# A perceiver block's self attention re-laid: x1 turned by TensorE with a centred weight, swaps as products, scores and attend on 32-row tiles

## What was changed

x_b (x plus the bias) and its centred form x_c are made on VectorE in the loop of the cross attention, and so is a centred copy of Wo. TensorE then adds up x1 (from x_b and the projection) in one bank, and the turned, centred x1 in two others, which ScalarE and VectorE copy out; the statistics read the bank of x1. GpSimd exchanges neighbouring columns of Wk and Wq in the loop, and the swapped k and q come as products of their own, so that rope has no shuffle; each of its multiplications and sums covers 256 columns. A key block holds two heads instead of eight and is written by ScalarE alone. The scores are 32 products on tiles of 32 rows, and the rows of the causal mask come in the same way. The value products are two sets of 32 on tiles of 32 x 32, one head each, so that ScalarE's copy already has the right heads. The rows of the second Wo are reordered on the host to fit. Of the `warm` calls of this stage 3, 2, 1, 1 and 6 matmuls go, and one of 5 becomes 3.

```diff
-        rope_bank = {"k0": sbk[0], "k1": sbk[1], "q0": sbk[2], "q1": kv[0]}
+        side_bank = {"k": kvb[:, 0:D], "ks": kvb[:, D:2 * D], "q": obk[:, 0:D], "qs": tb[1][:, 0:D]}
         other_bank, xin_bank = kv, (sbk[:2], tb)
-        v2_bank, score, attended = tb[1], (kv[1], obk), sbk[:2]
+        v2_bank, inverse_bank = tb[1], sbk[:2]
         hid_bank = (kv[0], kv[1], sbk[2], obk)
-        proj2_bank = tb[0]
+        proj2_bank = sbk[2]
...
-            warm(tb[0], 3)
+            pe.wait_ge(*dve_x("x_c"))
+            for c in range(C):
+                mm(tb[c][:, 0:P], x_c[:, c * P:(c + 1) * P], ident, start=True, stop=False)
+            mm(sbk[2][:, 0:D], ident, x_b[:], start=True, stop=False)
             pe.wait_ge(d_late, 16)
+            pe.wait_ge(*dve_x("wo_c1"))
             for j in range(C):
                 pe.wait_ge(*dve_a(f"att{j}"))
-                m = mm(sbk[2][:, 0:D], att[:, j], wo[:, j], start=(j == 0), stop=(j == C - 1))
+                for c in range(C):
+                    m = mm(tb[c][:, 0:P], wo_c[:, j, c * P:(c + 1) * P], att[:, j], start=False, stop=(j == C - 1))
+                    if j == C - 1:
+                        m.then_inc(pe_e.sem, 1)
+                m = mm(sbk[2][:, 0:D], att[:, j], wo[:, j], start=False, stop=(j == C - 1))
             m.then_inc(pe_e.sem, 1)
-            warm(sbk[0], 2)
-            pe.wait_ge(*dve_a("x1"))
...
             pe.wait_ge(*act_xT("x2"))
             pe.wait_ge(*dve_xT("x2"))
-            for n, c in kinds:
-                if (n, c) == ("q", 0):
+            for n, (w, side) in enumerate(((wks, "k"), (wqs, "q"))):
+                for z in range(2):
+                    if z:
+                        pe.wait_ge(*pool_w(f"exchanged{side}1"))
+                        w = exchanged[:, n]
+                    for c in range(C):
+                        m = product(side_bank[side + "s" * z][:, c * P:(c + 1) * P],
+                                    [(w[:, j, c * P:(c + 1) * P], xT2[:, j]) for j in range(C)])
+                    m.then_inc(pe_p.sem, 1)
+                if n == 0:
                     pe.wait_ge(*pool_i("ones"))
                     pe.wait_ge(*dve_n[1]("diagonal"))
                     mm(tb[0][:, 0:P], ones[:], diagonal[:], start=True, stop=True).then_inc(pe_p.sem, 1)
-                w = wks if n == "k" else wqs
-                product(rope_bank[name(n, c)][:, 0:P], [(w[:, j, c * P:(c + 1) * P], xT2[:, j]) for j in range(C)]
-                        ).then_inc(pe_p.sem, 1)
+            pe.wait_ge(d_cst, 16)
+            pe.wait_ge(*act_x("x1"))
+            for r in range(NQ):
+                rows32 = slice(Q * r, Q * (r + 1))
+                for b in range(B):
+                    mm(sbk[r][S * b:S * (b + 1), 0:4 * S], ident[rows32, rows32], over(k_("causal")[rows32], 4, 1), start=True, stop=False)
+            pe.wait_ge(*dve_p("sumq"))
+            pe.wait_ge(*act_p("kblk1"))
+            for f in range(2):
+                for c in range(C):
+                    for r in (2 * f, 2 * f + 1):
+                        rows32 = slice(Q * r, Q * (r + 1))
+                        for b in range(B):
+                            m = mm(sbk[r][S * b:S * (b + 1), c * 2 * S:(c + 1) * 2 * S], roped[rows32, 1, c, S * b:S * (b + 1)],
+                                   kblk[rows32, c, b].rearrange("p h k -> p (h k)"), start=False, stop=(c == C - 1))
+                m.then_inc(pe_ss.sem, 1)
             product(v2_bank[:, 0:D], [(xT2[:, j], wvs[:, j]) for j in range(C)]).then_inc(pe_p.sem, 1)
-            pe.wait_ge(*pool_w("causal8"))
-            for c in range(C):
-                for b in range(B):
-                    mm(score[c][S * b:S * (b + 1), 0:8 * S], ident[:, 0:S], causal8[:], start=True, stop=False)
             pe.wait_ge(*dve_d("sin"))
-            warm(tb[0], 5)
-            def self_scores(c):
...
+            warm(tb[0], 3)
+            def self_attend(f):
+                pe.wait_ge(*dve_s(f"pT{f}"))
+                if f:
+                    pe.wait_ge(*act_s("att0"))
+                for h in range(2):
+                    for t in range(NQ):
+                        r, c = 2 * f + t // C, t % C
+                        dims = slice(c * P + Q * r, c * P + Q * (r + 1))
+                        for b in range(B):
+                            keys32 = slice(S * b, S * (b + 1))
+                            m = mm(rest[b][Q * t:Q * (t + 1), f * S:(f + 1) * S], vz[keys32, h, dims], pT2[keys32, f, 2 * t + h],
+                                   start=(h == 0), stop=(h == 1))
                 m.then_inc(pe_ss.sem, 1)
-            def self_attend(c):
-                pe.wait_ge(*dve_s(f"pT{c}"))
...
+            def inverse_sums(c):
+                pe.wait_ge(*act_s(f"rep{c}"))
+                mm(inverse_bank[c][:, 0:P], ri_rep[:, c].rearrange("p h d -> p (h d)"), ident, start=True, stop=True
+                   ).then_inc(pe_ss.sem, 1)
+            pe.wait_ge(*act_p("v1"))
+            self_attend(0)
+            pe.wait_ge(*dve_s("sub1"))
             pe.wait_ge(d_bo, 16)
             mm(proj2_bank[:, 0:D], ones[0:1], bo[:], start=True, stop=False)
-            pe.wait_ge(*act_p(f"v{B - 1}"))
-            self_attend(0)
             self_attend(1)
-            for c in range(C):
-                pe.wait_ge(*act_s(f"rep{c}"))
-                mm(score[c][:, 0:P], ri_rep[:, c].rearrange("p h d -> p (h d)"), ident, start=True, stop=True
-                   ).then_inc(pe_ss.sem, 1)
+            inverse_sums(0)
+            inverse_sums(1)
...
-            act.wait_ge(*pe_x("x2"))
-            A(xT2[:, 1], tb[1][:, 0:P], ACT.Copy).then_inc(act_xT.sem, 1)
...
+            act.wait_ge(*pe_e("x1T0"))
+            A(xT2[:, 0], tb[0][:, 0:P], ACT.Copy).then_inc(act_xT.sem, 1)
+            act.wait_ge(*dve_n[1]("stats"))
+            A(x1[:], sbk[2][:, 0:D], ACT.Copy).then_inc(act_x.sem, 1)
+            act.wait_ge(*dve_p("sumk"))
+            for h in range(2):
+                A(kblk[:, :, :, h], roped[:, 0].rearrange("p c (b k) -> p c b k", b=B), ACT.Copy, scale=k_("pairhead")[:, h:h + 1]
+                  ).then_inc(act_p.sem, 1)
             def self_exps(c):
                 act.wait_ge(*dve_s(f"sub{c}"))
                 A(ex[:, c], sc[:, c], ACT.Exp).then_inc(act_s.sem, 1)
-            key_blocks(0, range(4))
-            key_blocks(1, range(4))
+            def values_apart(h):
+                heads = "p (g t d) -> p g t d"
+                A(vz[:, h].rearrange(heads, t=2, d=DK)[:, :, h], v2_bank[:, 0:D].rearrange(heads, t=2, d=DK)[:, :, h], ACT.Copy,
+                  scale=rstd[:, 1:2]).then_inc(act_p.sem, 1)
+            self_exps(0)
             act.wait_ge(*pe_p("v"))
             act.wait_ge(*pool_i("vz"))
             act.wait_ge(*pool_n("rstd1"))
             values_apart(0)
             values_apart(1)
-            self_exps(0)
-            values_apart(2)
-            values_apart(3)
             self_exps(1)
-            def first_heads(c):
-                act.wait_ge(*pe_ss(f"a{c}"))
...
+            def attended(f):
+                act.wait_ge(*pe_ss(f"a{f}"))
+                A(att_v[:, f], rest_all[:, :, f * S:(f + 1) * S], ACT.Copy).then_inc(act_s.sem, 1)
+            def inverses(f):
+                act.wait_ge(*dve_s(f"rinv{f}"))
+                A(ri_rep[:, f], over(ri2[:, 8 * f:8 * f + 8], DK, 2), ACT.Copy).then_inc(act_s.sem, 1)
+            attended(0)
+            inverses(0)
+            inverses(1)
+            attended(1)
...
-            pool.wait_ge(d_x, 16)
-            pool.wait_ge(d_rows, 16)
-            TT(x_b[:], x_sb[:], rows[:, 1], ALU.add).then_inc(pool_i.sem, 1)
-            pool.wait_ge(d_cst, 16)
-            pool.tensor_copy(causal8[:].rearrange("p (h k) -> p h k", h=8), over(k_("causal"), 8, 1)).then_inc(pool_w.sem, 1)
+            pool.wait_ge(d_late, 16)
+            for n, w in enumerate((wks, wqs)):
+                for z in range(2):
+                    pool.tensor_copy(exchanged[:, n].rearrange("p c (m t) -> p c m t", t=2)[:, :, :, z],
+                                     w.rearrange("p c (m t) -> p c m t", t=2)[:, :, :, 1 - z]).then_inc(pool_w.sem, 1)
             deviation(1)
-            for c in range(C):
-                pool.wait_ge(*dve_p(f"sumk{c}"))
-                TT(kblk[:, c].rearrange("p b (h k) -> p b h k", h=8)[:, :, 4:8],
-                   over(roped[:, 0, c].rearrange("p (b k) -> p b k", b=B), 4, 2),
-                   over(over(k_("headmask")[:, 4:8], S, 2), B, 1), ALU.mult).then_inc(pool_b.sem, 1)
             deviation(2)
...
+                if b == 0:
+                    dve.tensor_tensor_reduce(x_b[:], x_sb[:], rows[:, 1], 1.0, 0.0, ALU.add, ALU.add, accum_out=x_sum[:]
+                                             ).then_inc(dve_x.sem, 1)
+                    dve.wait_ge(*dve_x("x_b"))
+                    STT(x_c[:], over(x_sum[:, 0], D, 1), -1.0 / D, x_b[:], ALU.mult, ALU.add).then_inc(dve_x.sem, 1)
+                if b == 1:
```

(119 more changed lines are left out.)

47 lines of the change are left out of this document (5 added, 42 removed).

## The computation

```python
def _layernorm(x, eps=1e-05):
    m = x.mean(-1, keepdims=True); v = x.var(-1, keepdims=True)
    return (x - m) / sqrt(v + eps)

def _L0_xattn_ref(query, key, value, mask, Wq, bq, Wk, bk, Wv, bv, Wo, bo):
    # 16 heads of 16; scores over 257 keys, softmax, times v
    ...
    return out @ Wo.T + bo

def _L0_attn_ref(x, Wq, Wk, Wv, Wo, bo):         # H = 16 heads of HD = 16
    def _rope(t):
        ...
        x1, x2 = (t[..., ::2], t[..., 1::2])
        rot = stack([-x2, x1], axis=-1).reshape(t.shape)
        return t * cos + rot * sin
    q, k, v = (heads(x @ W.T) for W in (Wq, Wk, Wv))
    q, k = _rope(q), _rope(k)
    add_mask = where(i[:, None] >= i[None, :], 0.0, -10000.0)
    scores = einsum('bhqd,bhkd->bhqk', q, k) * (1 / 16) + add_mask
    out = einsum('bhqk,bhkd->bhqd', softmax(scores), v)
    return joined(out) @ Wo.T + bo

# x: (32 batches, 32 positions, 256), float32
x = x + _L0_xattn_ref(_layernorm(x), ctx_1024, ctx_1024, mask, ...)   # x1 in the kernel
x = x + _L0_attn_ref(_layernorm(x), ...)                              # x2 in the kernel
x = x + _L0_ffn_ref(_layernorm(x), ...)     # 8 experts, each takes its best 8 of 32 positions
```

## Baseline

| | |
|---|---|
| time, median of 3 (lowest to highest) | 84.57 us (84.42 to 84.72) |
| time of the profiled execution | 84.52 us |
| its span, slowest core (all cores) | 82.7 us (79.2 to 82.7) |
| busy, whole span: PE, PEld, DVE, ACT, POOL | 70.0, 45.9, 44.0, 30.8, 13.4 us |
| busy from 38.50 to 54.40 on that core: PE, DVE, ACT, POOL | 14.79, 12.03, 6.57, 2.86 us |
| granted TensorE clock, 38.50 to 54.40 | 1.00 on every core |
| granted TensorE clock, 61.40 to 82.70 | 0.83 on that core |
| DMA, 38.50 to 54.40 | 346 GB/s, until about 65 us |

### One profiled run, no edit

How to read it: one execution, slowest core, us unless ns; L and a number is a source line. 1 busy time by engine, 2 the same in 40 slices (tenths; PEclk the granted TensorE clock), 3 DMA queues, 4 the chain that set the end, 5 groups by cost and what they waited for, 6 DMA issues and landing times.

```text
span 82.7 us, 2031 instructions; the slowest of 8 cores (79.2 to 82.7 us)
## 1 busy us (share of the span) xinstructions
PE 70.0 (85%) x820; PEld 45.9 (55%) x820; DVE 44.0 (53%) x149; ACT 30.8 (37%) x83; POOL 13.4 (16%) x25
## 2 busy tenths in 40 slices
PE   0026999988899999999899799997799999999960
PEld 0013787765697797875286235644666455555520
DVE  1221803569938549895759997764870343320050
ACT  0602234798763936820104946403056222000000
POOL 6370000746910000000034500003000000000000
PEclk9999999999999999999999999999999988888886
DMA  1979999999999999999999999999999300000001
GB/s 30 234 182 288 283 344 309 338 349 333 325 356 341 345 360 333 321 337 325 364 341 357 349 333 345 337 353 333 349 364 329 147 0 0 8 0 0 0 0 63
DMA packets 4194, 20.89 MB, mean 253 GB/s; under 512 B 469, under 2 KB 986, under 8 KB 2010
## 3 DMA queue, kind: packets, MB, share of 16 engines
q1 hardware_dynamic: 3754, 20.17, 73.1%
q10 hardware_dynamic: 432, 0.60, 2.5%
HBM read 20.64 MB, written 0.13 MB: 251 GB/s over the span
## 4 chain that ended last, share of the span: by engine, by line
PE 68%; DVE 16%; DMA 8%; issue 2%; ACT 1%; SPq 1%; DVEq 0%
PE kvb L360 11%; PE scores L629 10%; DMA wk<-in_wk 8%; PE scores L360 6%; PE scores L616 5%; PE tb L423 4%; PE obk L360 4%; PE scores L355 3%; PE obk L616 3%; PE scores L412 2%; PE kvb L616 2%; PE obk L439 2%; PE tb L360 2%; DVE rs L969 2%; DVE roped L973 2%
## 5 line engine op out<-in xcount | busy, mean ns | idle before, releaser
L677 ACT ACTIVATE probs<-scored,nmax 128x257 f32<-128x257 f32 x16 | 8.0, 502 | 2.5 <-DVE nmax L863 2.5
L629 PE MATMUL scores<-w,hidT 128*32 128x256 f32 x128 | 8.8, 437 | 0.0
L863 DVE CUSTOM_DVE_ANT_0 scored<-scores,mask_all 128x257 f32<-128x257 f32 x16 | 5.8, 419 | 1.9 <-PE scores L412 1.9
L629 PEld LDWEIGHTS scores<-w,hidT 128*32 128x32 f32 x128 | 4.6, 124 | 3.6
L790 POOL TENSOR_TENSOR ctxL<-ctxT,ctxH 128x516 fp32r<-128x516 f32 x3 | 3.9, 1307 | 11.0 <-ACT ctxH L664 11.0
L402 PE MATMUL tb<-cst,xn 128*128 128x128 f32 x2 | 0.7, 434 | 5.7 <-DVE xn L849 5.7
L423 PE MATMUL tb<-cst,probs 128*128 128x128 f32 x32 | 5.1, 280 | 0.4 <-ACT probs L677 0.4
L355 PE MATMUL scores<-zeros 128*128 128x512 bf16 x19 | 5.1, 380 | 0.1
L795 POOL TENSOR_TENSOR var<-mv,eps 128x1 f32<-128x1 f32 x3 | 0.6, 187 | 27.4 <-DVE mv L834 27.4
L870 DVE COPY pT<-tb 128x512 f32<-128x512 f32 x4 | 2.8, 692 | 3.1 <-PE tb L423 3.1
L616 PE MATMUL scores<-w,xin 128*32 128x256 f32 x64 | 4.2, 407 | 0.0
(11 more groups left out here) (209 smaller groups left out, 155.7 us busy)
## 6 DMA issues: line engine op xcount, KB each, us to landing
w<-in_w SPq DMA_DIRECT2D x16, 1024.0 KB, 20.8
late<-in_late SPq DMA_DIRECT2D x1, 1288.0 KB, 11.6
ctxT<-in_ctx SPq DMA_DIRECT2D x3, 258.0 KB, 8.6
ctxT<-in_ctx ACTq DMA_DIRECT2D x1, 258.0 KB, 3.0
wk<-in_wk SPq DMA_DIRECT2D x1, 256.0 KB, 6.3
wv<-in_wv ACTq DMA_DIRECT2D x1, 256.0 KB, 6.5
wq<-in_wq SPq DMA_DIRECT2D x1, 256.0 KB, 6.6
rows<-in_rows SPq DMA_DIRECT2D x1, 256.0 KB, 8.4
```

The lines of the kernel that those rows point to most:

```text
L629: m = mm(y_bank[g][Q * j:Q * (j + 1), 0:D], hidT[e // 2][:, e % 2, k], w2[e][:, k], start=(k == 0), stop=(k == HC - 1))
L677: A(probs[:, h, r % 2, 0:KEYS], scored[:, i % RING], ACT.Exp, bias=nmax[:, i:i + 1], scale=-1.0, accum_out=rsum[:, b, r:r + 1]).then_inc(a ...
L863: dve.tensor_tensor_reduce(scored[:, i % RING], sbk[r][:, 0:KEYS], mask_all[:, b, 0:KEYS], -1.0, 3e38, ALU.add, ALU.min, accum_out=nmax[:, ...
```

## On the chip

The edit cost 5.2% of the run time.

The new kernel took 89.19 us (median of 4 runs, 88.77 to 91.61) against 84.50 us (84.40 to 84.72) for the kernel before on the same chip: 1.052 times as long, 95% interval 1.043 to 1.061. It is slower by about 4.7 us. In some executions of either kernel cores of one die have a lower clock and the time is longer, as in the one of 91.61 us; the ratios leave these out, and where too few others are left a ratio of medians stands without an interval.

What follows compares the result with a forecast made beforehand. The prediction took a serial hand-over between TensorE, VectorE and ScalarE, 38.5 to 54.4 us, as the bound, with expert weights not waited for. Its terms: 84.6 - 2.1 - 0.7 + 0.3 = 82.1 us, range 80.9 to 83.5.

Steps and rivals of the forecast that it cites:

- I add 0.3 us: Cross attention's loop: x_b and x_c on VectorE before the first turned copy, with possible stretching by GpSimd, cost 0.3 us.
- The strongest way to slower: Without fillers TensorE idles ahead of the scores, its clock falls to 1.2 GHz, loop loses 1 us: 85.3 us; slower 0.07.
- First piece: After cross attention: TensorE makes the turned, centred x1 itself; k products start near 40.0, deviations product 0.6 us earlier.
- Second piece: Rope: six 256-column operations replace sixteen; first maximum near 46.1 instead of 48.23, 2.1 us gained, including 0.6 from earlier deviations.
- Third piece: Self attention, maximum to projection: two value copies instead of four before the second exponential, no joining of heads; 0.7 us gained.
- The tail of experts should only shift.: Experts at the end of the kernel: they should only move in time with the stage before, no gain or loss given.

## Review

### Why the prediction was wrong

The forecast was 82.1 us, 2.4 us less than before; measured were 89.2, 4.7 more. The main cause is that TensorE stopped twice, with a fall of its clock behind each stop: 1.56 us in the loop of the cross attention, which came 3.3 us late by it, and 2.86 us inside the self attention, which with the low clock cost 4.7 us on the slowest core. The self attention by itself did get shorter, by 1.3 us.

- **The loop: "I add 0.3 us" for x_b and x_c on VectorE. This term was ten times too small.** The step that failed was to weigh 0.8 us of work against 0.57 us of idle time and to put GpSimd's stretching down as small. The order of two engines decides here: VectorE's multiplication that repeats the last key's probabilities began 0.06 us ahead of GpSimd's subtractions before and 0.12 us behind them after, and took 1.25 us in place of 0.21. TensorE then idled 1.56 us, its granted clock fell to half for over 3 us, and the output of the cross attention came 3.3 us late on the slowest core (2.9 in the median of all cores). The old kernel with just these two operations on VectorE took 85.59 us against 82.83, 2.8 more; the new one with them a batch later, and the sum over Wo a little later, took 85.73 where, on a chip as fast, it takes 88.76. One core in each of two further traces shows that it is the order and not the work: with both operations in place, but GpSimd's subtractions starting 0.03 and 0.05 us behind that multiplication, it took 0.2 us, TensorE did not stop in the loop, and the clock stayed full there.
- **The gap: no step of the prediction counted TensorE's instructions.** The new scores and value products are 32 and 64 products of two passes, each pass with its own weight load: 128 and 256 instructions, where the old ones were 32 and 128. From 49.3 to 53.4 us TensorE went through 278 matmuls and weight loads. It then stood still, for 2.86 us on the slowest core and 2.15 to 3.25 over all, and went on 1.0 to 1.6 us after a read of 16 KB of instructions had landed. With the large weights asked for only after the stage, that read began 0.8 to 1.5 us behind the first score product in place of 3.8 to 4.9, and no core stopped; with 64 small instructions put ahead, the stop came behind the same number of instructions, in another operation. That is the evidence; the exact rule by which the read is started was not measured. The Trainium skill, "Runtime: NRT & Kernel Launch", section "Instruction fetch mechanics", states that instructions come in blocks of 16 KiB, 256 to a block, the next one fetched while the current one runs, and that the cost of a boundary is mostly hidden. The sizes agree with the trace (seven reads of 16 KB); that the cost is hidden holds for the other six, at which no gap of over 1 us stands, and not for this one, which cost 2.9 us on the slowest core.
- **"The strongest way to slower": the clock falls for want of filler matmuls, 85.3 us.** The clock did fall to 1.2 GHz, but from 55.0 to 61.8 us on the slowest core: it was full up to the gap and fell inside it. The cause named, idling ahead of the scores, was not the one at work: TensorE idled 0.74 us there and kept its clock. Without the gap (weights asked for late), the clock was 1.00 through the stage on seven of eight cores with the fillers gone just the same. On the eighth it was at half for 3.4 us from 54.7, so that the missing fillers may still cost something; no run put them back. The same forecast gave the loop a loss of 1 us, where 3.3 were measured.
- **First piece: the product that brings in the deviations 0.6 us earlier.** Missed: from the second multiplication of att, the output of the cross attention, to the statistics it takes 2.33 us after and 2.29 before. The products that add x_b and x_c ran until 42.1, past the moment (41.6) when the first half of att was ready, and the projection has 12 recorded matmuls where it had 4 (1.9 us in place of 1.1), so x1 was complete at 43.9. Only the k products came earlier, by 0.9 us, and they are not what the tables of angles wait for.
- **Second piece: rope in six wide operations without GpSimd.** Held: from the diagonal of the deviations to the first maximum 4.43 us against 6.07, a gain of 1.6 us where 1.5 (2.1 less the 0.6 above) was forecast; the last sum of rope took 0.43 us and none was stretched.
- **Third piece: 0.7 us from the maximum to the projection.** Missed: with the gap taken away it takes 6.49 us (6.25 to 6.49 on the seven cores with full clock) against 6.14. The second set of value products had its turned tile at 52.04 and began at 52.64, behind the product that brings in the bias, and the inverse sums, the multiplications and the projection follow it one after the other.
- **"The tail of experts should only shift."** Missed in favour of the new kernel on this chip: the clock in the experts was 1.00 and not 0.81, and from the probabilities to the end it took 2.4 us less. Before, four of the eight cores had this lower clock, the slowest among them; no run shows why the new kernel escaped it. On another chip, where the kernel before keeps its clock, this gift is absent and the ratio is 1.075.

The sum on the slowest core: +3.3 (loop) -1.6 (rope) +4.6 (gap of 2.86, 0.3 of longer order, the rest low clock) +0.5 (low clock up to the probabilities) -2.4 (experts) = +4.4 us of span, which is 87.1 less 82.7. Without gap and low clock, the stage from the output of the cross attention to the probabilities is 1.3 us shorter than before (18.55 with the weights asked for late, against 19.82, on different chips), not the 2.8 forecast. Under the full weight stream, on two cores that stopped for only 0.2 us when 64 instructions were put ahead, it took 18.65.

Open stays in part why the new kernel with both cures (x_b and x_c a batch later, 64 instructions ahead), at 84.37 us, is still 1.9 us above the kernel before. In its trace two causes stand on different cores. On cores 3 and 6 gaps of 1.33 and 1.20 us, and on cores 4 and 5 gaps of only 0.76 and 0.65, were followed by half the clock for 3.4 us; on cores 0 and 1 the clock was 0.81 in the experts, from 66 us on. The two cores with neither span 80.5 and 80.0 us. No run separates the two causes or shows the kernel with no stop at all.

### What to carry to other kernels

Count instructions as well as time: an fp32 product on a small tile costs two loads and two passes in the stream, and a stretch that runs through 280 instructions in 4 us under a saturated DMA can outrun the reading of its own program (here at 345 GB/s). The profile shows this as idle time of all cores at one instruction, with "issue" as its releaser, and a packet of the instruction queue in it. And before work is put into the idle time of VectorE, see which GpSimd instruction starts just behind it: what is lost is not the overlap but nearly the whole length of that instruction, and then, on many cores, the clock of TensorE.

### What the runs showed of the hardware

- An idle stretch of TensorE of only 1.56 us was followed by half the clock for 3.4 us on all 8 cores of the new kernel. With 32 small products ahead all 8 had the same stretch, and the clock fell on 4 of them, for 3.4 or 6.8 us. So the same gap does not always bring the fall, and no run shows what decides; it is worth about 3 us a core (the output of the cross attention at 38.3 to 38.9 us on the four cores whose clock stayed, 40.7 to 42.3 on the others). The fall also came behind gaps of 0.65 to 0.77 us, on three cores in two runs.
- A VectorE multiplication of two tiles in SBUF took 1.25 us in place of 0.21 when it began 0.12 us behind a GpSimd subtraction. The Trainium skill, "SBUF — State Buffer", section "Who interferes with whom", says that a VectorE instruction with two inputs in SBUF contends with a GpSimd instruction that reads SBUF, and that the order of issue decides which of them blocks. The trace agrees: a subtraction takes 1.29 us (mean of three), and begun 0.03 to 0.06 us ahead of it the multiplication kept its 0.2 us.
- The read of one 16 KB page of instructions took 0.9 to 1.3 us with the DMA engines else idle and 0.9 to 1.4 us under 345 GB/s of weights. What differed was its start: 0.8 to 1.5 against 3.8 to 4.9 us behind the same instruction. TensorE went on 1.0 to 1.6 us after it had landed.
